# A rotation table formed one step earlier on GpSimd, and one rounding put ahead of an exponential on ScalarE

**Profile.** The page is one execution under the profiler, slowest core; times in us unless marked ns, Lnnn a source line. Parts: engine busy times, 40 slices in busy tenths (PEclk is TensorE's granted clock), DMA queues, the critical chain, the costliest instruction groups (busy, mean ns, idle before and its releaser), DMA issues. The chain is left out here.

```text
span 1358.3 us, 29237 instructions
## 1 busy us (share of the span) xinstructions
PE 1291.7 (95%) x8896; PEld 1164.5 (86%) x8896; DVE 880.8 (65%) x2235; ACT 876.2 (65%) x2412; POOL 916.4 (67%) x1131
## 2 busy tenths in 40 slices
PE   4899999998899999999999999999999999999999
PEld 3788889987789988988888888999888999988887
DVE  6766666667576656667866667666767666566644
ACT  4666666666576666667766666766666666666740
POOL 6667777767667776777767777677767677776600
PEclk9899999999999999999999999999999999999999
DMA  6754444545555545445656444455656445454511
GB/s 208 234 172 148 130 136 139 160 139 191 166 166 155 148 140 150 141 142 159 195 165 183 139 142 130 132 156 159 195 169 182 127 145 163 136 152 133 164 48 62
DMA packets 73250, 207.09 MB, mean 152 GB/s; under 512 B 12176, under 2 KB 12464, under 8 KB 73008
## 3 DMA queue, kind: packets, MB, share of 16 engines
q0 software_dynamic: 40960, 134.25, 34.5%
q1 hardware_dynamic: 31392, 69.53, 15.8%
q10 hardware_dynamic: 816, 2.29, 0.5%
HBM read 195.77 MB, written 12.36 MB: 153 GB/s over the span
## 5 line engine op out<-in xcount | busy, mean ns | idle before, releaser
L1121 POOL DMA_INDIRECT kv_rows<-in_kv,step_idx x512 | 513.8, 1003 | 169.3 <-issue 140.9
L688 ACT ACTIVATE soft<-soft,min_all 128x544 f32<-128x544 f32 x256 | 191.5, 748 | 214.2 <-DVE min_all L882 214.1
L882 DVE CUSTOM_DVE_ANT_0 soft<-SX,mask 128x544 f32<-128x544 f32 x256 | 184.7, 722 | 148.5 <-PE SX L181 148.5
L462 PEld LDWEIGHTS O<-pT,kv_rows 128*128 128x128 f32 x2048 | 260.6, 191 | 21.1 <-ACT pT L675 5.8
L462 PE MATMUL O<-pT,kv_rows 128*128 128x128 f32 x2048 | 271.1, 275 | 5.1 <-ACT pT L675 3.8
L181 PE MATMUL SX<-kT,qT_hi 128*128 128x288 f32 (+1 forms) x1024 | 222.3, 306 | 2.4 <-DVE qT_lo L916 2.4
L675 ACT ACTIVATE pT<-PT 128x640 f32<-128x640 f32 x256 | 179.6, 701 | 41.5 <-PE PT L451 37.8
L898 DVE TENSOR_TENSOR oT_lo<-O,oT_hi 128x128 fp32r<-128x128 f32 x256 | 73.7, 288 | 159.5 <-ACT oT_hi L682 159.5
L1141 POOL TENSOR_TENSOR rstd<-meansq,minus_half 128x4 f32<-128x4 f32 (+1 forms) x96 | 100.3, 1045 | 113.2 <-DVE meansq L870 112.2
L902 DVE TENSOR_TENSOR kT<-KT,kT 128x512 fp32r<-128x512 f32 x256 | 175.3, 685 | 1.5 <-ACT kT L647 1.5
L407 PE MATMUL KT<-ident,kv_rows 128*128 128x128 f32 x1024 | 158.6, 278 | 18.3 <-DMA kv_rows<-in_kv,step_idx 13.9
(11 more groups left out here) (206 smaller groups left out, 2464.5 us busy)
## 6 DMA issues: line engine op xcount, KB each, us to landing
mask<-mask_rows SPq DMA_DIRECT2D x64, 272.0 KB, 4.1
stage<-in_wqkv SPq DMA_DIRECT2D x22, 512.0 KB, 4.2
x_raw<-in_xT SPq DMA_DIRECT2D x32, 256.0 KB, 2.7
kv_rows<-in_kv,step_idx POOLq DMA_INDIRECT x512, 3.7
stage<-in_wo SPq DMA_DIRECT2D x16, 512.0 KB, 3.9
y_tile<-y_running SPq DMA_DIRECT2D x32, 256.0 KB, 2.7
y_running<-y_tile SPq DMA_DIRECT2D x31, 256.0 KB, 2.2
out<-kv_rows SPq DMA_DIRECT2D x8, 256.0 KB, 2.0
```

The source lines that it names most:

```text
L462: nc.tensor.matmul(O[:, 0:P], kv_rows[:, b, c, GK * D + h * D:GK * D + (h + 1) * D], pT[:, c * P:(c + 1) * P], start=c == 0, stop=False)
L688: nc.scalar.activation(probs[:, p % 2, 0:KEYS], scores[:, p % 2, :], ACT.Exp, bias=min_all[:, p:p + 1], scale=-1.0, accum_out=den[:, p:p + ...
L882: V.tensor_tensor_reduce(scores[:, p % 2, :], SX[:, SX_AT:SX_AT + KEYS], mask[:, b, :], 1.0, BIG, ALU.add, ALU.min, min_all[:, p:p + 1]).t ...
L1121: G.indirect_dma_start(kv_rows[:, b, c, :], None, kv[:, :], bass.IndirectOffsetOnAxis(ap=step_idx[:, b * LC + c:b * LC + c + 1], axis=0)). ...
```

**Timings so far.**

- time, median of 3 runs: 1361.86 us (1361.12 to 1362.47)
- the profiled execution: 1360.15 us, span 1358.3 us
- TensorE busy: 1291.7 us, 95%
- TensorE weight load busy: 1164.5 us, 86%
- VectorE busy: 880.8 us, 65%
- ScalarE busy: 876.2 us, 65%
- GpSimd busy: 916.4 us, 67%
- mean granted TensorE clock: 0.996

**Reference program.**

```python
q, k, v = x @ Wq.T, x @ Wk.T, x @ Wv.T       # 32 query heads, 8 key heads, D = 128
q, k = rope(rmsnorm(q) * qw, pos), rope(rmsnorm(k) * kw, pos)
k_all = concat([k_cache[block_table], k]); v_all = concat([v_cache[block_table], v])
scores = where(valid, q @ k_all.T / sqrt(D), -1e30)
y = x + softmax(scores) @ v_all @ Wo.T       # then a dense layer with gated low-rank experts
```

**Change tried.** On ScalarE, for the seventh pair (p = 6) of each tile, the rounding of O is issued before the first exponential of the next tile instead of after it. On GpSimd the eight products that form the table of the tile after next are issued after the third block's sum and before its power, instead of at the end of the tile. In both places the instructions are the same, only their order differs.

```diff
@@ ScalarE, body, for p in range(PAIRS)
+                    if p + 2 == PAIRS:
+                        take_o_hi(i, p)
                     if p + 2 < PAIRS:
                         exponent(i, p + 2)
                     elif p + 2 == PAIRS and not last:
                         exponent(i + 1, 0)
...
-                    take_o_hi(i, p)
+                    if p + 2 != PAIRS:
+                        take_o_hi(i, p)
@@ GpSimd
-            def rotate_sum(i, k):
+            def rotate_sum(i, k, table_of=None):
...
                 G.tensor_tensor(rope_u[:, 0:w], rope_u[:, 0:w], rope_v[:, 0:w], ALU.add).then_inc(sm["sum_ready"], 1)
+                if table_of is not None:
+                    make_table(i + 1, table_of)
                 make_rstd(i, k)
...
-                rotate_sum(i + 1, 2)
+                rotate_sum(i + 1, 2, None if final and fixed and t == TILES - 2 else (t + 2) % TILES if fixed else t + 2)
                 next_values(2)
                 pool.wait_ge(kv_in[b], (i + 1) * 16 * LC)
                 take_indices(tn, b, ROWS, 2 * i + 3)
-                if not (final and fixed and t == TILES - 2):
-                    make_table(i + 2, (t + 2) % TILES if fixed else t + 2)
```

**Forecast.** The prediction took TensorE, busy for 95% of the span, as the bound, so only its waits could be won: 4 to 5 us (rounding) plus 1 us (rotation), 5 to 6 us off 1361.86, giving 1356.5 us, range 1352.5 to 1361.5.

**Effect.** New time over old: 1.0025, so close to no change.

The kernel after takes 1365.46 us (median of 18 runs, 1363.99 to 1368.63) against 1362.20 us before on the same chips (median of 18 runs): a ratio of 1.0025, 95% interval 1.0016 to 1.0035. The change costs about 3.3 us.

What follows compares the result with a forecast made beforehand.

Steps and rivals of the forecast that it cites:

- it fits, so it costs nothing: GpSimd before the power: the table's eight products, 2.26 us, fit into 3.46 us of idle time, ending near 675.8.
- The strongest way to the other side: Late product: rounding holds exponential and eighth copy; table delays power 2.26 us in some tiles; about 1368 us; slower: 0.10.
- The right step with the wrong size: the rounding: Seventh pair: rounding and remainder about 0.6 us earlier; 4 to 5 us of TensorE's 6.0 us of waits won.
- the exponential has room to come later: Behind the moved rounding: exponential 0.3 us later at no cost, its reader, the reciprocal, beginning over a microsecond after its end.
- the key remainder holds the output's remainder back: On VectorE, seventh pair: the key remainder holds the output's remainder until 675.83, though the rounding starts near 675.64.
- its 676.2 for the remainder's end: In the tile read: with the rounding moved, the output's remainder ends near 676.2 instead of 676.85.
- The claim that the rotation comes earlier: After the moved table: the rotation comes earlier, winning 1 us of the 2.6 us TensorE waits in 8 places.
- the earlier gathers: Tile's end, freed 2.26 us: next gather only 0.6 us earlier in this tile; next sum waits 4.87 us for VectorE anyway.

**Why the prediction was wrong.**

**The main cause.** The change made the kernel slower, by 0.25%, because the table's eight products on GpSimd now run while VectorE normalises the eighth pair's probabilities, and they hold that operation up: it takes 1.74 us on the average of the tiles instead of 0.55 us. With both moves in place and only that one operation in a form that does not collide (a `tensor_scalar` that also sums its row), the kernel took 0.9876 of the time before (0.9857 to 0.9895) instead of 1.0025. The same form without the moved table left the time within the interval of what it was (0.9897 against 0.9908), so it is the collision that it removes.

**How the stall reaches TensorE.** Worked out from the timelines as a mean over all tiles, in us, with a tile cut where TensorE starts to turn (transpose) each pair's probabilities:

```
                          4th to 5th turn  7th to 8th  8th to next tile's 1st  whole tile
before                         4.70           3.15              9.92             39.91
the rounding moved alone       4.74           3.15              9.51             39.59
the table moved alone          4.59           3.55             10.32             40.67
both (the change)              4.59           3.55              9.83             40.15
both, other form               4.59           3.17              9.38             39.31
rounding alone, other form     4.71           3.17              9.43             39.49
```

Before, the normalisation ended 0.90 us ahead of the turn that reads it. A stall of 1.2 us uses that up and delays the turn by 0.4 us. The rest of VectorE's list comes late with it. Behind the eighth turn TensorE now waits for the key remainder in 30 of the tiles, 14.5 us in all, where before it waited 7.8 us for gathered rows; over the whole run its waits for the key remainder went from 3.8 to 18.0 us. Against the rounding alone the change has 0.40 + 0.32 us more in these two parts and 0.15 us less in the part from the fourth to the fifth turn. That is 0.56 us a tile, or 17.4 us over 31 tiles; the two spans differ by 18.5 us (1365.1 and 1346.6 us). Against the kernel before, the rounding's gain makes up for most of it: 0.24 us a tile, or 7.3 us, stay, and the spans differ by 6.8 us (1365.1 and 1358.3).

**The step that failed: "it fits, so it costs nothing".** The prediction looked at the table's move as time on GpSimd's own list: 2.26 us of products in a gap of 3.46 us before the power. There it was right: in the changed kernel the power still waits 1.20 us on the mean for VectorE's mean square behind the last product, at least 1.14 us in every tile, and with the other form 0.51 us on the mean. What it did not ask is what the other engines do in that gap, and so it put the effect of the products on VectorE at nothing; it was 1.2 us of stall in nearly every tile, a loss of about 17 us (1365.46 against 1348.10 us with the rounding alone). A row of the kernel before gave a warning: the normalisation had a mean of 564 ns, while most took 504 ns and nineteen of 256 took over 1 us, each of these beside the rotation's sum or its scaling on GpSimd. The strongest way to the other side that it named was a power delayed by the products and an exponential held back by the rounding. At 1368 us its size came near by luck; neither mechanism is what happened.

**The right step with the wrong size: the rounding.** It was to win 4 to 5 us, from 6.0 us of waits for the output's remainder in 19 places. Alone it won 12.4 us (1360.48 to 1348.10). The list of waits counts only idle time beyond the modelled end of the matmul before, and so it showed a part of the delay: from the start of the key turn to the start of the output projection behind it TensorE took 0.79 us on the mean before and 0.41 us with the rounding alone, while 6.0 us in the list are 0.19 us a tile. Measured from the start of the eighth pair's turn, the output projection began at 1.76 us on the mean before and at 1.43 us with the rounding alone, and the turn of the second rotated block at 4.47 and 4.08 us: 0.33 to 0.39 us a tile, which is 10.6 to 12.5 us over 32 tiles. That the exponential has room to come later was right: TensorE's wait for normalised probabilities stayed at 0.2 us. The prediction's reading that the key remainder holds the output's remainder back was off, since it ends at 675.83 and the moved rounding only at about 675.91; its 676.2 for the remainder's end does not change.

**The claim that the rotation comes earlier** held: TensorE's wait for it fell from 2.6 to 1.3 us. Its price when it comes late is larger than this list suggests. With the products made to wait for the normalisation, the power began at 1.78 us after the eighth turn instead of 1.02 us with the rounding alone and took 1.48 us instead of 1.19, TensorE waited 10.4 us for the rotation, and the kernel took 1358.92 us, 11 us more than with the rounding alone.

**Open.** With the collision away, the moved table may be a small gain in itself: 0.9876 with it and 0.9897 without, both with the other form; the two intervals overlap. TensorE's waits for gathered rows fell from 11.5 to 4.2 us between these two. Without the moved table 5.2 us of them, in three places, lay between the fourth and the fifth turn; none is left there with it, and that part takes 4.59 us instead of 4.71. The prediction had put the earlier gathers at nothing. The shorter waits fit the fourth sequence's gather starting earlier, but which of the steps brings them was not tried. Nor was a place for the products where they meet neither the normalisation nor a late power.

**What to carry to other kernels.**

Before moving work into an engine's idle gap, look at what the neighbouring engine runs in that gap: here a `tensor_scalar` of VectorE in SBUF was held up over five or six short operations of GpSimd that followed one another, and took 1.7 to 1.8 us instead of 0.50. If the collision cannot be avoided by placing, change the form of the operation that is held up; in this kernel an operation slower by 0.28 us by itself was worth about 20 us (ratio 1.0025 to 0.9876) through the stall it avoided. Size a move on the bottleneck engine by when its next operation starts in every tile, not only by the idle time that the list of waits shows.

**What the runs showed of the hardware.**

A `tensor_scalar` of 128x544 in SBUF took 0.50 us undisturbed, and beside a row of 128x64 products of GpSimd 1.67 to 1.84 us in 29 tiles and 3.37 us in one; in the last two tiles, which have no products there, the eighth took 0.50 us. The 3.37 us began beside the rotation's sum of 1.28 us, ahead of the products. In all 30 tiles the operation ended 0.30 us behind the sixth product, whether it started during the first, the second or before them, and the seventh took 0.51 us instead of 0.31. So it was held up across the starts of several products, but not to the end of the row of eight; why it got through between the sixth and the seventh is not shown. The form with a row sum took 0.78 us for the same data, in every tile, with and without the products beside it; a read of the accumulator of 0.08 us follows it. The key remainder, which reads one operand from PSUM, and the minimum kept their means (685 and 684 ns, 722 and 720 ns before and after).
